# Four-network graph kernel: the norm between the second and the third network moved strip by strip into the chain of layers, with the third network's plain sum as the chain's fifth layer

## What was changed

`layer_norm` and `split_rows` between the second and the third network are no longer called on the path without overflow, and the plain sum is layer 5 of the second network's chain. In layer 4 each chunk that has left its accumulator is added with its bias to A (x). When a strip's turn comes, TensorE transposes its seven blocks of x into PSUM (`turn_x`), VectorE takes statistics over the features, which now lie along the free axis, ScalarE takes the root and applies scale, shift and relu into `y`, and from `y` the high and low halves of the fifth layer's rows are made. TensorE transposes `y` back (`turn_y`) and ScalarE copies it to H. The edge sums' load into C and the setting of C's row of ones, which stood in `layer_norm`, are now issued in the fifth layer, the load on the queue of the table pieces.

```diff
@@ -2309,6 +2309,7 @@
           (5, 0), (5, 1)]
 TURNS = [0, 1, 2, 3, 4, LAST_S, 5]
 TURN_AT, TURN_LAST_AT, OWN_AT = 2, 12, 12
...
+def layer_chain(k, kinds, v, dst, layers, at_scale, tbuf, factor=None, out=None):
 
     nc = k.nc
...
+    conv = kinds[-1] == "conv"
+    sage = [one == "sage" for one in kinds]
+    norm = sage.index(False) - 1 if sage[0] else None
     full = NS - 1
     used, acc_full, acc_read, row_in = k.sem("table_used"), k.sem("acc_full"), k.sem("acc_read"), k.sem("row_in")
     summed, moved, ready = k.sem("layer_summed"), k.sem("layer_moved"), k.sem("layer_ready")
...
@@ -2383,6 +2389,10 @@
         hot = k.edge_loc[:, :, :, :].rearrange("p c i t -> p (c i t)")[:, 0:2 * GH * P].bitcast(F16).rearrange(
             "p (b t c) -> p b t c", b=2, c=P)
         out_rows = dst[:, :].rearrange("p (b f) -> p b f", f=D)
+        if norm is not None:
+            y = sb("y_c", [P, US, D], F32)
+            st, mv = sb("st_c", [P, US, 6], F32), sb("mv_c", [P, US, 2], F32)
+            rs, sh = sb("rs_c", [P, US], F32), sb("sh_c", [P, US], F32)
...
                         stores[piece + R + 2] = (l, s)
                 for n in range(R, total):
+                    if norm is not None and n == ((norm + 1) * DENSE + 1) * NH:
+                        sp.wait_ge(acc_read.h, acc_read.at(count(norm, DENSE - 1, 1)))
+                        sp.dma_start(k.C[0:3 * DE, :], k.ea_sums[0:3 * DE, ELEFT:ELEFT + NP]
+                                     ).then_inc(k.sem("easum_in").h, 16)
                     sp.wait_ge(used.h, used.at(n - R + 1))
                     load_piece(k, sp, tbuf, n // NH % DENSE, n % NH, n % R)
...
                 pool.wait_ge(gdl_ok.h, gdl_ok.at(1))
                 for l in range(L):
+                    if norm is not None and l == norm + 1:
+                        pool.wait_ge(acc_read.h, acc_read.at(count(norm, DENSE - 1, 1)))
+                        g.memset(k.C[3 * DE:3 * DE + 1, :], 1.0)
                     pool.wait_ge(hr_out.h, hr_out.at(16 * (len(ROW_STORES) + l * NU)))
...
@@ -2498,11 +2515,36 @@
                     T.matmul(k.bank[2 + q][:, 0:chunk_width(s, q)], layers[l][0], v[:, chunk_of(s, q)], start=True,
                              stop=True).then_inc(summed.h, 1)
 
+                def turn_x(s):
+
+                    j = turned[norm, s]
+                    for q in range(2):
+                        pe.wait_ge(x_ok.h, x_ok.at(CHUNKS.index((s, 1)) + 1))
+                        if s == TURNS[0]:
+                            pe.wait_ge(z_lo.h, z_lo.at(2 * (j - 1) + q + 1))
+                        else:
+                            pe.wait_ge(h_out.h, h_out.at(2 * (TURNS.index(s) - 1) + q + 1))
+                        for i, b in enumerate(blocks_of(s, q)):
+                            mm = T.transpose(k.bank[4 + q][:, i * P:(i + 1) * P], k.A[:, b * P:(b + 1) * P], k.idf[:, :])
+                        mm.then_inc(xT_full.h, 1)
+
+                def turn_y(s):
+
+                    for q in range(2):
+                        pe.wait_ge(y_ok.h, y_ok.at(2 * TURNS.index(s) + q + 1))
+                        for i in range(*HALVES[q]):
+                            mm = T.transpose(k.bank[4 + q][:, (i - HALVES[q][0]) * P:(i - HALVES[q][0] + 1) * P],
+                                             y[:, i, :], k.idf[:, :])
+                        mm.then_inc(yT_full.h, 1)
+
                 def turn(l, s):
 
                     j = turned[l, s]
                     leaves = l == L - 1
                     if leaves and not conv:
+                        return
+                    if l == norm:
+                        turn_x(s)
                         return
                     pe.wait_ge(ready.h, ready.at(count(l, s, 1)))
                     for q in range(2):
...
+                                mm = T.matmul(to, block_v, layers[l + 1][1 if sage[l] else 0], start=True, stop=True)
                         mm.then_inc((o_T if leaves else z_full).h, 1)
 
                 for l in range(L):
                     for s in range(DENSE):
                         for i in range(NH):
                             if l and s == 0 and i == 0:
-                                pe.wait_ge(z_lo.h, z_lo.at(2 * (turned[l - 1, DENSE - 1] - 1) + 2))
+                                pe.wait_ge(z_lo.h, z_lo.at(2 * (turned[l - 1, DENSE - 1] - (2 if l - 1 == norm else 1)) + 2))
                             if l and s == 0 and PIECES[i][0] == DENSE - 1:
                                 pe.wait_ge(z_lo.h, z_lo.at(2 * turned[l - 1, DENSE - 1] + 2))
                             dense_piece(l, s, i)
+                            if i == TURN_Y_LAST_AT and s == 0 and l - 1 == norm:
+                                turn_y(LAST_S)
                             if i == TURN_AT:
                                 for e in events(l, s)[0:1]:
                                     if e[1] != LAST_S:
                                         turn(*e)
-                            if i == OWN_AT and sage:
+                            if i == TURN_Y_AT:
+                                for e in events(l, s)[0:1]:
+                                    if e[0] == norm:
+                                        turn_y(e[1])
+                            if i == OWN_AT and sage[l]:
                                 for q in range(2):
                                     own_term(l, s, q)
...
@@ -2547,9 +2595,36 @@
             def _(act):
                 A = nc.scalar
 
+                def normal(s):
+
+                    j, m = turned[norm, s], TURNS.index(s)
+                    for q in range(2):
+                        act.wait_ge(mv_ok.h, mv_ok.at(2 * m + q + 1))
+                        at = slice(*HALVES[q])
+                        A.activation(rs[:, at], mv[:, at, 1], ACT.Sqrt, bias=k.eps[:, 0:1]).then_inc(root_ok.h, 1)
+                    for q in range(2):
+                        act.wait_ge(inv_ok.h, inv_ok.at(2 * m + q + 1))
+                        if m:
+                            act.wait_ge(z_lo.h, z_lo.at(2 * (j - 1) + q + 1))
+                        for i in range(*HALVES[q]):
+                            to = k.bank[4 + q][:, (i - HALVES[q][0]) * P:(i - HALVES[q][0] + 1) * P]
+                            ins = A.activation(y[:, i, :], to, ACT.Relu, scale=rs[:, i:i + 1], bias=sh[:, i:i + 1])
+                        ins.then_inc(y_ok.h, 1)
+                        act.wait_ge(y_ok.h, y_ok.at(2 * m + q + 1))
+                        b = blocks_of(s, q)
+                        A.activation(rows[(norm + 1) % 2][:, b[0]:b[-1] + 1, 0, :], y[:, slice(*HALVES[q]), :], ACT.Copy,
+                                     scale=scale(0, norm + 1)).then_inc(z_hi.h, 1)
+                    for q in range(2):
+                        act.wait_ge(yT_full.h, yT_full.at(2 * m + q + 1))
+                        b = blocks_of(s, q)
+                        A.activation(v[:, b[0] * P:(b[-1] + 1) * P], turn_bank(q, len(b)), ACT.Copy).then_inc(h_out.h, 1)
+
                 def high(l, s):
 
                     if l == L - 1:
+                        return
+                    if l == norm:
+                        normal(s)
                         return
                     for q in range(2):
                         b = blocks_of(s, q)
@@ -2561,7 +2636,7 @@
                 def replace(l, s, q):
 
                     at = chunk_of(s, q)
-                    if sage:
+                    if sage[l] and l != norm:
                         act.wait_ge(moved.h, moved.at(count(l, s, q)))
                         A.activation(v[:, at], dst[:, at], layers[l][2], bias=layers[l][3]).then_inc(ready.h, 1)
...
@@ -2598,9 +2673,42 @@
                                     k.gdl[:, i // GU, i % GU * GH:(i % GU + 1) * GH].unsqueeze(2).to_broadcast([P, GH, P]),
                                     ALU.is_equal).then_inc(hot_ok.h, 1)
 
+                def link(ins):
+
+                    links[0] += 1
+                    ins.then_inc(n_link.h, 1)
+                    dve.wait_ge(n_link.h, n_link.at(links[0]))
+
+                def moments(s):
+
+                    j, m = turned[norm, s], TURNS.index(s)
+                    for q in range(2):
+                        dve.wait_ge(xT_full.h, xT_full.at(2 * m + q + 1))
+                        for i in range(*HALVES[q]):
+                            ins = V.bn_stats(st[:, i, :], k.bank[4 + q][:, (i - HALVES[q][0]) * P:(i - HALVES[q][0] + 1) * P])
+                        link(ins)
+                        for i in range(*HALVES[q]):
+                            ins = V.bn_aggr(mv[:, i, :], st[:, i, :])
+                        ins.then_inc(mv_ok.h, 1)
+                    for q in range(2):
+                        at = slice(*HALVES[q])
+                        dve.wait_ge(root_ok.h, root_ok.at(2 * m + q + 1))
+                        link(V.reciprocal(rs[:, at], rs[:, at]))
+                        V.scalar_tensor_tensor(sh[:, at], mv[:, at, 0], -1.0, rs[:, at], ALU.mult, ALU.mult
```

(59 more changed lines are left out.)

## The program it belongs to

```python
h = jnp.maximum(_layernorm(x, axis=-1), 0.0)
x = x + _L0_gnn_ref(h, src, dst, ...)
h = jnp.maximum(_layernorm(x, axis=-1), 0.0)
...
# _L1_gnn_ref: four layers of the second network; relu after all but the last
for l in range(4):
    agg = segment_sum(h[src], dst) / maximum(deg, 1.0)[:, None]
    h = h @ W_self[l] + agg @ W_neigh[l] + bias[l]
...
x = x + h                                   # residual
h = jnp.maximum(_layernorm(x, axis=-1), 0.0)  # the norm that the change moves
...
# _L2_gnn_ref: its messages need the plain sum of h[senders] by receiver,
# and the sums of the edge attributes
aggregated = segment_sum(concatenate([h[senders], edge_attr], -1) @ W_message.T, receivers)
...
```

## Baseline

| what | number |
|---|---|
| median of the runs | 3185.68 us |
| the profiled execution's own time | 3191.37 us |
| its span | 3189.8 us |
| PE busy | 2915.9 us (91%) |
| DVE, ACT, POOL busy | 1059.6, 707.9, 1112.0 us |
| pooling matmuls of the chains (L2461), 8232 of them | 1600.8 us, 353 ns each |
| accumulator to B (L2632), 128x448 | 57.2 us for 84, 680 ns each |
| transposes of the split (L1271), 128x128 f32 | 8.6 us for 49 |
| load of C from the factors, 3136.0 KB | 13.0 us from issue to landing |

### One profiled run, no edit

The page is one execution under the profiler, slowest core; times in us unless marked ns, Lnnn a source line. Parts: engine busy times, 40 slices in busy tenths (PEclk is TensorE's granted clock), DMA queues, the critical chain, the costliest instruction groups (busy, mean ns, idle before and its releaser), DMA issues. The chain is left out here.

```text
span 3189.8 us, 43519 instructions
## 1 busy us (share of the span) xinstructions
PE 2915.9 (91%) x18793; PEld 1732.1 (54%) x18793; DVE 1059.6 (33%) x1870; ACT 707.9 (22%) x1149; POOL 1112.0 (35%) x1012
## 2 busy tenths in 40 slices
PE   1699969998999789999999999999799877999998
PEld 1688835554444335555555555554455664555554
DVE  5899923334200341111111111113311483222122
ACT  4699911212100220000000000001100383011000
POOL 5000013332000014544562663663166101653564
PEclk6799979999999889999999999999899997999999
DMA  8134599993676146656665665664566213665665
GB/s 265 35 126 135 178 225 178 185 168 83 158 151 143 33 143 181 172 165 182 177 171 163 177 177 163 180 170 113 154 180 177 83 55 107 180 182 163 175 173 153
DMA packets 768375, 492.75 MB, mean 154 GB/s; under 512 B 362500, under 2 KB 749836, under 8 KB 767568
## 3 DMA queue, kind: packets, MB, share of 16 engines
q1 hardware_dynamic: 705362, 395.76, 50.4%
q0 software_dynamic: 30112, 62.69, 6.9%
q10 hardware_dynamic: 32702, 31.44, 3.2%
HBM read 334.89 MB, written 76.82 MB: 129 GB/s over the span
## 5 line engine op out<-in xcount | busy, mean ns | idle before, releaser
L2461 PE MATMUL acc<-tbuf,hs 128*128 128x448 fp8e4 x8232 | 1600.8, 353 | 24.3 <-DVE B L2632 8.9
L2428 POOL DMA_INDIRECT grow<-hrows,glist x882 | 939.2, 1065 | 790.3 <-PE acc L2486 389.9
L2461 PEld LDWEIGHTS acc<-tbuf,hs 128*128 128x128 f16 x8232 | 799.3, 98 | 754.3 <-issue 42.5
L2597 DVE TENSOR_TENSOR edge_loc<-iota,gdl 128x768 f16<-128x768 bf16 x147 | 139.7, 956 | 754.7 <-PE acc L2486 608.8
L731 PE MATMUL quad<-K,S 128*128 128x196 bf16 x1568 | 278.0, 250 | 17.7 <-DVE K L655 17.7
L1907 PE MATMUL acc<-tbuf,hs 128*128 128x512 fp8e4 (+1 forms) x1300 | 280.0, 369 | 14.5 <-DMA tbuf<-table 14.5
L711 ACT ACTIVATE stage<-quad 128x784 fp8e4<-128x784 f32 x392 | 287.4, 838 | 11.7 <-PE quad L731 5.9
L735 PE MATMUL deg<-K,S 128*128 128x196 bf16 x1568 | 276.9, 248 | 0.0
L1636 PE MATMUL acc<-tbuf,hs 128*128 128x512 fp8e4 (+1 forms) x1300 | 268.7, 367 | 0.0
L2566 ACT ACTIVATE H<-B,vectors 128x448 f32<-128x448 f32 (+2 forms) x56 | 37.4, 668 | 809.8 <-DVE B L2637 571.5
L2417 POOL MEMSET grow<- 128x3072 f16 x3 | 8.0, 2661 | 596.2 <-POOLq L1227 385.2
(11 more groups left out here) (312 smaller groups left out, 1935.3 us busy)
## 6 DMA issues: line engine op xcount, KB each, us to landing
tbuf<-table SPq DMA_DIRECT2D x294, 448.0 KB
tbuf<-table SPq DMA_DIRECT2D x294, 336.0 KB
table<-stage SPq DMA_DIRECT2D x6, 5488.0 KB
grow<-hrows,glist POOLq DMA_INDIRECT x882
hrows<-hs SPq DMA_DIRECT2D x28, 448.0 KB
feat<-in_edge_attr_dram ACTq DMA_DIRECT2D x27, 448.0 KB, 6.2
C<-factors ACTq DMA_DIRECT2D x2, 3136.0 KB, 13.0
table<-stage SPq DMA_DIRECT2D x2, 2744.0 KB
```

The costliest lines, as they stand in the source:

```text
L2428: g.indirect_dma_start(out=grow[:, n % 2, t, :], out_offset=None, in_=k.hrows[l % 2], in_offset=bass.IndirectOffsetOnAxis(k.glist[:, i // ...
L2461: mm = T.matmul(acc(s, h), rows[l % 2][:, g * US + r, part, :], counts[:, (r - lo) * STRIP + h * HALF:(r - lo) * STRIP + (h + 1) * HALF], ...
L2597: V.tensor_tensor(hot[:, n % 2, :, :], k.iota[:, 0:P].unsqueeze(1).to_broadcast([P, GH, P]), k.gdl[:, i // GU, i % GU * GH:(i % GU + 1) * ...
```

## Forecast, written ahead of the run

TensorE, running pooling matmuls back to back, was taken to bound this part. 60.1 - 17.3 - 8 - 3 - 1.5 = 30 us, clock about even, took 3185.7 to 3156 us; 8 in 10 between 3144 and 3170 us.

## Measured

The edit saved 1.1% of the run time.

The changed kernel takes 3148.99 us (median of 4 runs, 3147.66 to 3151.3) against 3185.68 us before (median of 4 runs, 3183.43 to 3189.53): a ratio of 0.9889, 95% interval 0.9877 to 0.9901, 1.1% faster. The forecast was 3156 us.

What follows compares the result with a forecast made beforehand.

Steps and rivals of the forecast that it cites:

- hole removed: Between the second network's fourth layer and the plain sum, TensorE's whole 60.1 us without pooling matmuls goes.
- 98 transposes: 49 transposes of x and 49 of y, interleaved with pooling on TensorE, cost 17.3 us at the old split's price.
- stall at the layer's end: At the fourth layer's end TensorE stalls about 8 us once, behind the gathered strip's 11 us chain on in-order VectorE.
- wait for the table at the edge sums' load: Load among the table pieces on their queue takes about 10 us; five pieces held ahead cover most, leaving 3 us.
- strip ends: The longer chain at the ends of strips costs 1 to 2 us, entered as 1.5 us.
- reduced clock: Most of 2 to 3 us lost behind the old hole returns; 2 us set against a possible dip from the new stall.
- Six strips of seven hide their statistics: Statistics on VectorE and ScalarE run hidden beside the pooling for six strips, but not for the gathered strip.
- The strongest way to slower: Strips' turns of y wait 5 us or more, row stores delay fifth-layer gathers, edge load starves TensorE: 3193 us.

## Review

### Why the prediction was right, and where its terms were off

The main cause of the gain: TensorE, which bounds these layers, no longer stands 60.1 us apart from its pooling while residual, norm and split of the rows run one behind the other. The work now runs on VectorE and ScalarE beside the pooling. Without that overlap the lighter form of the norm bought nothing: with the same new instructions run strip after strip between the layers instead, the hole was 58.8 us and the kernel took 3193.5 us, 0.3% slower than before the change, against 3149.0 us interleaved. In that run the strips also waited for each other; a hole in which they overlap was not tried. What the lighter form does is keep the bill small once the work is interleaved. TensorE was busy 40.6 us in the old hole and spends 10.8 us on the new transposes. The old form was not tried interleaved. An estimate from these numbers: moving its 40.6 us as they stand would have left some 20 us of the 60.1, or 26 us if they shrank with the clock (40.6 x 0.85 = 34.5 us), where the new form leaves 49 us.

The stretch between the start of the second network's fourth layer and the third network's update went from 556.6 to 519.0 us. The bill, each from the two traces:

| term | forecast, us | measured, us | how |
|---|---|---|---|
| hole removed | -60.1 | -60.1 | 2205.2 to 2265.3 us before |
| 98 transposes | +17.3 | +10.8 | 14 groups of 0.77 us |
| stall at the layer's end | +8 | +5.3 | wait for VectorE |
| wait for the table at the edge sums' load | +3 | +4.0 | wait for DMA |
| strip ends | +1.5 | about 0 | other waits for the accumulators: 3.7 us after, 4.0 us before |
| reduced clock | about 0 | +2.1 | 2.5 us gone behind the old hole, 1.65 and 2.9 us new behind the two idle stretches |
| sum | -30 | -37.9 | stretch: -37.7 |

The forecast set about 2 us won back behind the old hole against a dip behind the new stall, and so put the clock at nothing.

Point by point:

- *The hole comes out whole.* Right; also its reduced clock (224 matmuls took 44.9 us behind it, 42.4 us at full clock).
- *Each transpose costs 0.176 us, as in the old split.* This was the largest wrong term, 6.5 us too much. Between the pooling matmuls the clock is 1.00 and one costs 0.110 us. With all 98 issued twice, fourteen in a row took 1.53 us, 0.109 us each. The old 49 took 8.6 us for two reasons, and the mean granted clock of 0.81 is only one of them. In pieces of 2 us the clock was 0.50 and 0.65 up to 2254 us and 1.00 from there on, and in that second half TensorE waited for VectorE, whose 13 operations for the low halves of four blocks each took 8.65 us. The merged row of the 49 hides these waits; the view of their line alone has them as `DVE hs L1247: 1.7, 7`, 1.7 us in seven pieces. So of the 8.6 us about 5.4 us are the transposes at full clock, 1.7 us waits for VectorE, and the rest, an estimated 1.5 us, the reduced clock.
- *The gathered strip's chain is 11 us and stalls TensorE 8 us, because VectorE works in order.* The mechanism was right: the accumulator that TensorE needed was read only behind the strip's last low half. With two operations of VectorE moved behind the next strip's accumulators the stall fell from 5.3 to 1.2 us and the kernel took 3140.9 us. The size was off: the chain is 7.8 us (2207.6 to 2215.4), and the stall 5.3 us. The forecast multiplied counts by the mean duration of one instruction (485 ns for an activation, 278 ns for statistics, 155 ns for an aggregate). Instructions of one engine in a row overlap, and the same rows hold the right price, busy time over count: 52.5 us / 133 = 395 ns, 30.7 / 142 = 216 ns, 16.1 / 181 = 89 ns. In the new chain they pace at 375, 222 and 95 ns. For seven of each that is 4.9 us in place of 6.4 us, about half of the 3.2 us. The other half lies in the roots, copies and low halves, which the forecast did not list one by one, and in the overlap of the two engines, and was not split further. The Trainium skill, page "Perfetto Trace Analysis", section "Optimizing Scalar/DVE Operations", says that an instruction's fixed overhead looks about twice as long in the profile as it holds the engine, because half of it overlaps with the next instruction. The traces agree in kind: the mean is above the pace by 90, 62 and 66 ns an instruction.
- *The edge sums' load takes about 10 us on the DMA engines and costs 3 us.* It took 14.2 us to land and costs 7 us. The 10 us were scaled down from another load, of 3.1 MB in 13.0 us; the trace of the kernel before holds this very load (2352 KB), with 13.4 us. The wait itself was forecast well (4.0 us); the 2.9 us of reduced clock behind it were not in the sum. With 95 of its 96 rows left out the kernel took 3142.4 us and the stretch was 6.1 us shorter, though the clock behind the other stall cost 1.0 us more in that run. It is the load itself and not its place in the queue: issued on ScalarE's own queue it left a wait of 6.1 us and 3153.1 us in all. The Trainium skill, page "DMA: Bandwidth & Descriptors", section "Issuing engines are not separate DMA queues", says that DMAs run on the same 16 DMA engines and interleave there, whichever engine started them. The run agrees. Cut into twelve loads of eight partitions the load gained nothing either (3150.5 us): the DMA engines were then 0.98 to 0.99 busy for 60 us, and five short waits, 6.4 us together, replaced the long one.
- *The new stall's clock dip eats part of what the old one gives back.* Right in kind, but put too low: the two idle stretches of 5.3 and 4.0 us cost 4.6 us of reduced clock, more than the 2.5 us behind the 60 us hole.
- *Six strips of seven hide their statistics.* Right: no wait of TensorE for `y` is in the trace.
- *The strongest way to slower: 65 us against 60.1 us, 3193 us.* None of its three parts happened, beyond the 4.0 us for the table. Its own figures give 3190.6 us and not 3193 us; nothing else hangs on it.

The forecast was 7 us too high, and that it came so near is in part luck. The transposes, the stall and the strip ends were put 10.7 us too high together; the load and the clock were put 3.1 us too low, which took part of it back.

### What to carry to other kernels

Where a stage between two bound stages is a hole for the bounding engine, the gain from weaving it in is the hole less the work that still falls to that engine, at the price of that engine's full clock, plus every new idle stretch with the reduced clock behind it. Do not take a price from a stretch where the clock was low, or where the engine waited in short pieces that a merged row hides. Price a chain of small instructions by busy time over count, not by the mean. After the weaving, look for an in-order engine that waits for another inside the new work while the bounding engine waits for its next item: moving two instructions took 5.4 us off this layer's end.

### What the runs showed of the hardware that was not expected

- Seven 128x128 f32 transposes in a row on TensorE were busy 0.93 us at a granted clock of 1.00 (0.110 us from start to start) and 1.73 us at 0.50.
- An idle stretch of 5.3 us, behind 55 us at full clock, was followed by a granted clock of 0.83 over 10 us, one of 4.0 us by 0.76 over a stretch of 14 us that holds it. What the 28 pooling matmuls behind such an idle stretch lost does not follow its length: 1.65 us behind 5.3 us in the kernel after, 2.7 us behind 5.3 us with the small load, 2.9 us behind 4.0 us, 1.7 us behind 4.5 us, 2.1 us behind 5.0 us, 1.9 and 2.7 us behind 6.1 us. An idle stretch of 1.2 us, and five of 0.8 to 1.6 us within 39 us, left the clock at 1.00.
- With the chain run serially, TensorE about 45% busy, the granted clock was 0.50 over 40 us, which is 1.2 GHz, and 0.85 over the 16 us of pooling behind it, then 1.00.
- Loads of 196 KB to 8 partitions, one every 5 to 8 us beside a stream of the table, held the DMA engines at a share of 0.98 to 0.99 with 145 to 197 GB/s moved; one load of 2352 KB to 96 partitions beside the same stream went with 0.90 and 232 GB/s, and the stream without them has 0.65 with 183 GB/s.
